# A second buffer for the rotated query parts, and one subtraction moved from GpSimd to VectorE

## The edit

Groups 0 and 2 write their parts to a new buffer `parts_even`, groups 1 and 3 to `turned_parts`; a part waits for the copies of the group before the last. The new buffer lies on memory that holds `kmul` before it and `PT_hi`/`PT_lo` after it, so ScalarE waits ahead of group 0 and both writers of `PT_hi`/`PT_lo` wait ahead of the attention loop. VectorE makes the odd low part of group g - 1 between the second and third product of group g, where it made it between the latents of group g; that of group 2, which GpSimd made, is now VectorE's too.

```diff
@@ -140,6 +140,8 @@
         (qmul,), _ = lay(MUL_AT, ("qmul", [P, 4, S], F))
         (kmul, kturn), AT = lay(MUL_AT + 4 * 4 * S, ("kmul", [P, S], F), ("kturn", [P, S], F))
         assert AT <= SHARED_AT + 64 * S
+        (parts_even,), AT = lay(MUL_AT + 4 * 4 * S, ("parts_even", [P, 2, 2, S], F16))
+        assert AT <= SHARED_AT + 64 * S
         (Wvo_lo_s,), AT = lay(MUL_AT + 4 * 4 * S, ("Wvo_lo_s", [P, PAIRS, D], R))
         assert AT <= SHARED_AT + 64 * S
         (turned, turned_parts), AT = lay(SHARED_AT, ("turned", [P, 2, S], F), ("turned_parts", [P, 2, 2, S], F16))
@@ -155,6 +157,9 @@
         (x1b, x1T_hi0, x1T_lo0), AT = lay(
             PT_END, ("x1b", [P, 4, D], F), ("x1T_hi0", [P, KC, HALF], R), ("x1T_lo0", [P, KC, HALF], R))
         assert AT <= SHARED_AT + 64 * S
+
+        def parts_of(g):
+            return turned_parts if g % 2 else parts_even
 
         def tok(halves, t):
             return halves[t // 4][:, t % 4, :]
@@ -334,7 +339,7 @@
                     sp.wait_ge(rope_lo[j], b * GROUPS + g + 1)
                     for s in range(4):
                         sp.dma_start(Q_parts[32 * j:32 * j + 32, 4 * g + s, :, :],
-                                     turned_parts[32 * s:32 * s + 32, j, :, :]).then_inc(turned_out[j], 16)
+                                     parts_of(g)[32 * s:32 * s + 32, j, :, :]).then_inc(turned_out[j], 16)
 
                 for g in range(GROUPS):
                     if g == 3:
@@ -432,10 +437,10 @@
                 pool.wait_ge(k_rot, b + 1)
                 nc.gpsimd.tensor_tensor(K_lo[0:64, :], kmul[0:64, :], K_hi[0:64, :], ALU.subtract).then_inc(k_rot_lo, 1)
                 def rotary_parts_low(g, j):
-                    if g >= 1:
-                        pool.wait_ge(turned_out[j], b * 64 * GROUPS + 64 * g)
+                    if g >= 2:
+                        pool.wait_ge(turned_out[j], b * 64 * GROUPS + 64 * (g - 1))
                     pool.wait_ge(rope_hi, b * 2 * GROUPS + 2 * g + j + 1)
-                    nc.gpsimd.tensor_tensor(turned_parts[:, j, 1, :], turned[:, j, :], turned_parts[:, j, 0, :],
+                    nc.gpsimd.tensor_tensor(parts_of(g)[:, j, 1, :], turned[:, j, :], parts_of(g)[:, j, 0, :],
                                             ALU.subtract).then_inc(rope_lo[j], 1)
 
                 for g in range(GROUPS):
@@ -447,8 +452,6 @@
                                                 op).then_inc(rope_sum, 1)
                     if g < GROUPS - 1:
                         rotary_parts_low(g, 0)
-                    if g == GROUPS - 2:
-                        rotary_parts_low(g, 1)
 
                 def widen(group, h):
 
@@ -614,9 +617,11 @@
 
                 def rotary_parts_high(g, j):
                     act_.wait_ge(rope_sum, b * 2 * GROUPS + 2 * g + j + 1)
-                    if g >= 1:
-                        act_.wait_ge(turned_out[j], b * 64 * GROUPS + 64 * g)
-                    copy(turned_parts[:, j, 0, :], turned[:, j, :]).then_inc(rope_hi, 1)
+                    if g == 0:
+                        act_.wait_ge(k_rot_lo, b + 1)
+                    if g >= 2:
+                        act_.wait_ge(turned_out[j], b * 64 * GROUPS + 64 * (g - 1))
+                    copy(parts_of(g)[:, j, 0, :], turned[:, j, :]).then_inc(rope_hi, 1)
 
                 def exponent(tile, n):
 
@@ -678,6 +683,8 @@
                 exponent(b * PAIRS * TILES + 1, 1)
                 part_high(b * PAIRS * TILES + 1, 1, None)
                 act_.wait_ge(rope_sum, b * 2 * GROUPS + 2 * GROUPS)
+                for j in range(2):
+                    act_.wait_ge(turned_out[j], b * 64 * GROUPS + 64 * (GROUPS - 1))
                 pair_act(0, True, False)
                 with act_.Fori(1, PAIRS - 1) as p:
                     pair_act(p, False, False)
@@ -876,9 +883,9 @@
 
                 def rotary_parts_low(g, j):
                     dve.wait_ge(rope_hi, b * 2 * GROUPS + 2 * g + j + 1)
-                    if g >= 1:
-                        dve.wait_ge(turned_out[j], b * 64 * GROUPS + 64 * g)
-                    nc.vector.tensor_tensor(turned_parts[:, j, 1, :], turned[:, j, :], turned_parts[:, j, 0, :],
+                    if g >= 2:
+                        dve.wait_ge(turned_out[j], b * 64 * GROUPS + 64 * (g - 1))
+                    nc.vector.tensor_tensor(parts_of(g)[:, j, 1, :], turned[:, j, :], parts_of(g)[:, j, 0, :],
                                             ALU.subtract).then_inc(rope_lo[j], 1)
 
                 def latents_low(g, i):
@@ -893,6 +900,8 @@
                         if tile == j // 2 and j % 2 == 0:
                             dve.wait_ge(q_ps, b * 4 * GROUPS + 4 * g + tile + 1)
                         if g >= 1:
+                            if j == 2:
+                                rotary_parts_low(g - 1, 1)
                             dve.wait_ge(rope_sum, b * 2 * GROUPS + 2 * g - 1 + dst // 2)
                         nc.vector.tensor_tensor(qmul[:, dst, :], SS[tile][:, :], table[:, :],
                                                 ALU.mult).then_inc(rope_mul, 1)
@@ -910,13 +919,11 @@
                     if g == GROUPS - 1:
                         maximum(b * PAIRS * TILES, 0)
                     latents_low(g, 0)
-                    if 0 < g < GROUPS - 1:
-                        rotary_parts_low(g - 1, 1)
                     latents_low(g, 1)
 
                 def rotary_parts_high(g, j):
                     dve.wait_ge(rope_sum, b * 2 * GROUPS + 2 * g + j + 1)
-                    dve.wait_ge(turned_out[j], b * 64 * GROUPS + 64 * g)
+                    dve.wait_ge(turned_out[j], b * 64 * GROUPS + 64 * (g - 1))
                     nc.vector.tensor_copy(turned_parts[:, j, 0, :], turned[:, j, :]).then_inc(rope_hi, 1)
 
                 def transposed_low(tile2, n):
@@ -957,6 +964,9 @@
                                 maximum(t0 + m, m)
                         if first and n in (0, 2):
                             rotary_parts_high(GROUPS - 1, n // 2)
+                        if first and n == 0:
+                            for j in range(2):
+                                dve.wait_ge(turned_out[j], b * 64 * GROUPS + 64 * (GROUPS - 1))
                         transposed_low(pair * (TILES // 2) + n // 2, n + 1)
                         if first and n in (0, 2):
                             rotary_parts_low(GROUPS - 1, n // 2)
```

## What the kernel has to compute

```python
def _apply_rope(t, cos, sin):
    te, to = (t[..., 0::2], t[..., 1::2])
    c, s = (cos[None, :, None, :], sin[None, :, None, :])
    re = te * c - to * s
    ro = te * s + to * c
    return jnp.stack([re, ro], axis=-1).reshape(t.shape)
...
q_r = _apply_rope((c_q @ w_qr).reshape(b, s, H, DR), cos, sin)
q_n = (c_q @ w_uq).reshape(b, s, H, DN)
q = jnp.concatenate([q_r, q_n], axis=-1)
...
scores = jnp.einsum('bqhd,bkhd->bhqk', q, k) * scale
attn = jax.nn.softmax(scores, axis=-1)
```

## Baseline

| | us |
|---|---|
| median of 3 runs | 900.92 (900.05 to 901.59) |
| profiled execution, its own time | 901.27 |
| span of its trace | 899.4 |
| TensorE matmul busy | 862.3 (96%) |
| VectorE busy | 677.8 (75%) |
| ScalarE busy | 679.5 (76%) |
| GpSimd busy | 614.2 (68%) |
| mean granted TensorE clock | 0.988 |

### Profiler output for the unedited kernel

One profiled execution on the slowest core, in us unless ns is written; L12 is line 12 of the kernel. 1 busy time (PEld: TensorE's weight loads), 2 busy tenths in 40 slices (PEclk: granted clock), 3 DMA queues, 4 the chain that ended last, 5 costly groups with the idle time before them and its releaser, 6 DMA issues.

```text
span 899.4 us, 17019 instructions
## 1 busy us (share of the span) xinstructions
PE 862.3 (96%) x5188; PEld 503.6 (56%) x5188; DVE 677.8 (75%) x1065; ACT 679.5 (76%) x1095; POOL 614.2 (68%) x436
## 2 busy tenths in 40 slices
PE   9799889999999999999999978999999999999996
PEld 6468534444544445448786834444544445446875
DVE  1779987888888888873567997887888888885366
ACT  3554789999999999990453388999999999996142
POOL 0308867788878888882353887788887888887134
PEclk9899989999999999999999999999999999999999
DMA  9954899999999899996302599999899899999201
GB/s 243 266 204 100 175 201 185 176 184 173 172 185 174 164 177 190 163 183 194 142 1 59 129 190 197 175 179 192 162 175 194 166 172 186 174 169 168 98 1 47
DMA packets 424587, 145.81 MB, mean 162 GB/s; under 512 B 408268, under 2 KB 417184, under 8 KB 423776
## 3 DMA queue, kind: packets, MB, share of 16 engines
q1 hardware_dynamic: 423936, 143.43, 78.7%
q0 software_dynamic: 448, 1.57, 0.5%
q10 hardware_dynamic: 160, 0.26, 0.1%
HBM read 23.85 MB, written 7.60 MB: 35 GB/s over the span
## 4 chain that ended last, share of the span: by engine, by line
PE 73%; DVE 9%; ACT 4%; SPq 4%; POOL 4%; issue 4%; DMA 3%; DVEq 0%; ACTq 0%; POOLq 0%
PE Tb L1268 18%; PE OO L1239 13%; PE Sa L1239 12%; PE Sb L1239 8%; PE Ta L1250 5%; PE Sa L1386 3%; PE Sb L1386 3%; SPq L336 2%; SPq L367 2%; ACT probs L626 1%; DMA PT_dma<-P_parts 1%; PE OO L1416 1%; PE Sb L1278 1%; DVE small L902 1%; POOL turned L446 1%
## 5 line engine op out<-in xcount | busy, mean ns | idle before, releaser
L472 POOL TENSOR_TENSOR P_parts<-probs,P_parts 128x768 f16<-128x768 f32 x256 | 419.9, 1659 | 106.8 <-ACT P_parts L532 106.7
L532 ACT ACTIVATE P_parts<-probs 128x768 f16<-128x768 f32 x256 | 205.7, 842 | 6.9 <-DMA PT_dma<-P_parts 5.6
L926 DVE TENSOR_TENSOR PT_lo<-Ta,PT_hi 128x512 f16<-128x512 f32 x128 | 88.5, 691 | 63.0 <-ACT PT_hi L532 60.8
L902 DVE TENSOR_REDUCE small<-OO 128x1 f32<-128x1024 f32 x96 | 117.1, 1220 | 20.9 <-PE OO L1239 20.8
L1268 PE MATMUL Tb<-PT_dma,V_hi 128*64 128x512 f16 x768 | 132.1, 385 | 0.0
L626 ACT ACTIVATE probs<-OO,small,scales 128x1024 f32<-128x1024 f32 x96 | 115.4, 1202 | 18.0 <-DVE small L905 16.2
L1239 PE MATMUL OO<-K_hi,Q_parts 128*128 128x512 f16 x384 | 116.8, 386 | 9.5 <-ACT probs L626 7.8
L902 DVE TENSOR_REDUCE small<-Sa 128x1 f32<-128x1024 f32 x96 | 116.9, 1218 | 8.9 <-PE Sa L1239 8.9
L626 ACT ACTIVATE probs<-Sa,small,scales 128x1024 f32<-128x1024 f32 x96 | 115.5, 1203 | 4.9 <-DVE small L905 2.7
L1239 PE MATMUL Sa<-K_hi,Q_parts 128*128 128x512 f16 x384 | 115.5, 383 | 2.8 <-ACT probs L626 2.7
L902 DVE TENSOR_REDUCE small<-Sb 128x1 f32<-128x1024 f32 x64 | 77.9, 1217 | 12.0 <-PE Sb L1239 12.0
(11 more groups left out here) (306 smaller groups left out, 1553.0 us busy)
## 6 DMA issues: line engine op xcount, KB each, us to landing
Q_parts<-turned_parts SPq DMA_DIRECT2D x64, 128.0 KB, 2.4
TT<-ternary SPq DMA_DIRECT2D x2, 2304.0 KB, 8.4
Q_parts<-Q_parts SPq DMA_DIRECT2D x16, 256.0 KB, 3.3
PT_dma<-P_parts SPq DMA_TRANSPOSE x256, 3.9
ternary<-tern SPq DMA_DIRECT2D x1, 2304.0 KB, 6.9
xq<-in_L_attn_x_dram SPq DMA_DIRECT2D x2, 1024.0 KB, 10.0
wq_low<-Wq_lo SPq DMA_DIRECT2D x1, 2048.0 KB, 11.3
Wvo_lo<-wvo_low SPq DMA_DIRECT2D x8, 256.0 KB, 4.0
```

Of the source, the lines that this page charges most:

```text
L472: nc.gpsimd.tensor_tensor(P_parts[:, n % DEEP, 1, :], probs[n % DEEP][:, KP * P:S], P_parts[:, n % DEEP, 0, :], ALU.subtract).then_inc(par ...
L532: return nc.scalar.activation(o, i, ACT.Copy, scale=scale)
L902: nc.vector.tensor_reduce(nmax[:, n % 4:n % 4 + 1], scores_bank(n)[:, :], AX.X, ALU.max, negate=True).then_inc(row_max, 1)
L926: nc.vector.tensor_tensor(PT_lo[place].rearrange("p k (t q) -> p t k q", t=2), T_BANK[:, :].rearrange("p (t k q) -> p t k q", t=2, k=KP), ...
```

## Measured

The edit cost 0.7% of the run time.

The kernel after the change takes 906.57 us (median of 5 runs, 905.56 to 909.01) against 900.92 us before: a ratio of 1.007 with a 95% interval of 1.0054 to 1.0087, which is 4.9 to 7.8 us more. Its profiled execution took 906.36 us, and its span is 904.4 us against 899.4.

What follows compares the result with a forecast made beforehand. TensorE was taken to set the pace, with VectorE without margin at the end. Score tile 2 and the attention loop start 2.5 to 2.8 us later per batch, 5 us in all, giving 905.6 us, range 902.2 to 907.8.

Steps and rivals of the forecast that it cites:

- TensorE paces, and VectorE has no margin at the end: Query products: TensorE works without a gap; VectorE waits just 0.16 us for score tile one, its last latents delay TensorE 0.70.
- The second buffer is worth nothing: Part copies: ScalarE's waits, which the second buffer removes, lie in the shadow of TensorE's work; counted as nothing.
- VectorE stands for GpSimd in the new place, about 0.85 us each time: Behind each next group's second product: the odd part meets GpSimd's even one, 0.85 us standing plus 1.2 us work.
- The rhythm becomes 9.3 us, starts 1.9 us late and stays late until the last group: Group cycle: two sums 4.8, even low part 2.15, odd 1.2, product 1.14, about 9.3 us; 1.9 us late throughout.
- First maximum 3.2 us later, second by 2.5 to 2.8 us, in both batches, 5 us in all: Last group: third group's part on top moves first maximum from 98.1 to about 101.3, second by 2.5 to 2.8 us.
- GpSimd doesn't hand on its saved time: Last group: GpSimd loses 2.15 us of work, which it doesn't hand on.
- The forecast's way to a faster kernel: Odd low part slips ahead of GpSimd's without standing, probability parts start earlier: 899.5 us; faster by over 0.2% given 0.07.

Runs made afterwards that it cites:

- the six other kernels: The kernel before, and five variants of the change moving odd low parts back or elsewhere, or making GpSimd wait for VectorE; ratios to before 0.9992 to 1.0044.
- the repeat: The changed kernel run once more, unaltered, as yardstick beside the run with GpSimd's wait in the third group only; 909.52 us, ratio 1.0071 to the kernel before.

## Afterwards

### Why the prediction was right

The forecast was 905.6 us with a range of 902.2 to 907.8; 906.57 us was measured, beside 900.92 us before. The main cause of the slower time is where VectorE makes the odd low part (the subtraction that gives the low float16 half of the odd rotary row) of the third group: between the second and third product of the last group, just ahead of the first row maximum, where VectorE had only 0.16 us of slack before. With that one subtraction given back to GpSimd and all else as changed, the second row maximum comes 1.9 us earlier in each batch (34.75 us after the batch's first product instead of 36.69; 34.06 before the change) and the kernel took 902.49 us beside 902.48 us for the kernel before.

- **TensorE paces, and VectorE has no margin at the end.** Right. Before, TensorE's matmuls had no gap from 66 to 101 us of the first batch, and VectorE waited 0.16 us for the first score tile; after, VectorE doesn't wait, and TensorE stands 2.30 us instead of 0.70 us ahead of score tile 2, the first tile behind the last low latent parts.
- **The second buffer is worth nothing.** Right for the time: with the buffers alone the kernel took 902.24 us beside 902.48 us. Slightly off in the second batch, where the first maxima come 0.28 us earlier; the forecast had counted nothing.
- **VectorE stands for GpSimd in the new place, about 0.85 us each time.** Right: the odd low part takes 2.01 us between the products against 1.22 us free, so 0.8 us, in all six places. Where GpSimd's instruction was held back behind VectorE's, the part took 1.23 us. That it is a price on the path was shown for the third group: with the standing gone there, the second maximum came 0.77 us earlier in both batches. The Trainium skill, "SBUF — State Buffer", section "Who interferes with whom", says that a VectorE instruction with two SBUF inputs contends with a GpSimd instruction that reads SBUF, that the port pair they share is an exclusive lock, and that with at most one SBUF input, outside VectorE's two-port modes, it doesn't contend. The traces agree: 2.01 us for the subtraction with both inputs in SBUF, and 1.22 us, its usual time, for the product that reads PSUM beside the same GpSimd instruction.
- **The rhythm becomes 9.3 us, starts 1.9 us late and stays late until the last group.** The rhythm is right, 9.17 us against 8.5 us before. The lateness is mis-sized. GpSimd's sums of group 1 do start 1.95 us late, but the second of them no longer waits 1.22 us for VectorE's subtraction, so the even low part behind them is only 0.68 us late, and after two groups VectorE's second product of the last group is 1.33 us late (27.58 us after the batch's first product against 26.25). VectorE's short waits of before take up some of that: with the first two groups' parts between the products and the third back on GpSimd, the first maximum is 1.08 us late and the second 0.69 us, in the first batch. The forecast didn't count the wait that goes away.
- **First maximum 3.2 us later, second by 2.5 to 2.8 us, in both batches, 5 us in all.** Measured 3.03 us (32.93 against 29.90 after the first product) and 2.63 and 2.32 us, 4.95 us in all. The 2.32 us of the second batch lies under the forecast's 2.5: there a table load of ScalarE had already cost the kernel before about 0.28 us, which the second buffer removes. The 3.03 us is made up of 1.08 us from the first two groups and 1.95 us from the third one's part. The forecast carries 1.9 us instead of 1.08 and puts the third part on top without showing how the two make 3.2, so that its total came so close is partly luck. The 2.63 us of the first batch is made up, by kernels that each lack one piece of the change, of 0.69 us for the first two groups, 0.77 us for the third one's standing, and 1.17 us that is left, about the length of the subtraction itself (1.21). The forecast's time, 905.6 us, lies 4.7 us above 900.92, a little less than its own 5 us.
- **GpSimd doesn't hand on its saved time.** Right: it is busy 4.9 us less, and its waits for ScalarE's probability parts (P_parts in the attention loop) grew from 106.7 to 113.4 us in all.

The forecast's way to a faster kernel, that ScalarE's earlier parts let VectorE's slip in ahead of GpSimd's, didn't happen: both engines are released by the same sum, and VectorE has a product of 1.2 us to make first while GpSimd starts at once (76.81 and 76.74 us in group 1). That giving VectorE the work costs as much wherever it is put was also ruled out: with all three parts between the low latents the second maximum is 0.75 us late in the first batch instead of 2.63, 0.46 us in the second instead of 2.32, and the kernel took 903.56 us beside 902.48.

What stays open is how the rest of the 5.65 us between the medians is made up. After the second maximum the first batch lost another 0.63 us in one trace of the change (3.26 us from batch to batch, of which 2.63 lie ahead of it). But that stretch is 388.68 us there, 387.72 us in a second trace of the same kernel, and 387.15 to 388.55 us in the traces of the six other kernels (388.05 us before the change), so the 0.63 us can't be told from its scatter. The medians also carry a start-up that varies by several us.

### What to carry to other kernels

Look at what the other user of a shared port does at the moment into which you move an instruction. Here the slot right behind an event that released both engines cost 0.8 us of standing in all six places, while in the slot where GpSimd waited for VectorE the same subtraction took its usual 1.22 us. Work given to the engine that the next stage waits for is paid at the last group: there one subtraction of 2.01 us cost 1.94 us, while the two in the groups before cost 0.69 us together. And look for the waits that a move takes away as well as for those that it adds. When whole times scatter more than the effect, measure between two landmarks inside the trace, here 36.67 to 36.69 us in the four batches of two traces of the same kernel.

### What the runs showed of the hardware

The blocked time is inside the VectorE instruction's own duration, with no idle time and no releaser shown: only the comparison of one duration with another of the same instruction (2.01 against 1.22 us) tells of it.

TensorE's clock answered the same stand-still differently. In both batches of the change TensorE stood 2.30 us ahead of score tile 2. Stretches of the first batch follow, before and then after the change. After start, end and length come the busy times of PE, PEld, VectorE, ScalarE and GpSimd; then the granted clock, the DMA share and GB/s.

```profile
106.00:108.00 2.00, 1.85 (x11) 1.00 (x10) 1.93 (x4) 1.97 (x4) 2.00 (x2) 1.00 0.96 207
```

```profile
104.00:106.00 2.00, 1.57 (x6) 0.71 (x7) 1.72 (x3) 0.45 (x2) 1.81 (x2) 0.81 0.85 195
106.00:108.00 2.00, 2.00 (x7) 0.68 (x5) 1.44 (x2) 1.93 (x3) 0.05 (x1) 0.50 1.06 201
108.00:110.00 2.00, 2.00 (x9) 0.86 (x8) 1.01 (x1) 1.78 (x3) 1.64 (x1) 0.84 0.96 190
```

From 106 to 108 us the granted clock was 0.50, the lower level of 1.2 GHz, and for part of the stretches on both sides too; in the second batch of the same trace, after the same 2.30 us, it stayed at 1.00. In the trace of the repeat it was the other way round: 1.00 there in the first batch, 0.58 in the second between 534 and 538 us. That stretch, and TensorE's waits in the second batch of the repeat:

```profile
534.00:538.00 4.00, 4.00 (x13) 1.43 (x11) 2.17 (x5) 3.07 (x4) 1.92 (x2) 0.58 0.87 178
```

```profile
533.22 0.61 PE L1249 MATMUL OO<-K_hi,Q_parts 128*128 128x512 f16 x2 [2.30 <-DVE Q_parts L895]
...
547.46 0.96 PE L1249 MATMUL OO<-K_hi,Q_parts 128*128 128x512 f16 x2 [4.54 <-ACT probs L631]
```

Where the clock fell, the score tiles were longer, the third and fourth maximum came later, and a later wait for ScalarE was 4.54 or 4.63 us instead of 3.19. It looks like a side effect of the stand-still, and one that doesn't come every time: it came in two of the four batches with a stand-still of 2.30 us, and in none of the twelve batches of the other kernels, where TensorE stood 0.70 to 1.90 us ahead of this tile. No run shows the cause.

What such a fall costs stays open. In the two traces of the change the first batch took 425.37 us from batch to batch with it and 424.41 us without, 1.0 us apart, but the stretch behind the second maximum scatters as much among kernels without it (387.15 to 388.55 us). Nor is a fall at the start of the attention loop new. Before the change the clock was 0.50 from 116 to 120 us, around and behind a wait of 3.15 us for ScalarE, with no fall earlier in that batch:

```profile
116.00:120.00 4.00, 4.00 (x13) 2.07 (x12) 3.72 (x3) 1.71 (x4) 3.45 (x2) 0.50 1.02 198
```
